# Five splitting copies of the query and key planes: from GpSimd to ScalarE, inside the first two softmax groups

**Trace summary.** How to read it: one execution, slowest core, us unless ns; L and a number is a source line. 1 busy time by engine, 2 the same in 40 slices (tenths; PEclk the granted TensorE clock), 3 DMA queues, 4 the chain that set the end, 5 groups by cost and what they waited for, 6 DMA issues and landing times. The chain is left out here.

```text
span 1204.2 us, 25196 instructions
## 1 busy us (share of the span) xinstructions
PE 1080.4 (90%) x9412; PEld 472.4 (39%) x9412; DVE 978.6 (81%) x1938; ACT 769.9 (64%) x1461; POOL 592.7 (49%) x615
## 2 busy tenths in 40 slices
PE   6199899899499999999999999999998889899993
PEld 6066566565141222222222222222222256466753
DVE  5766966575979999999999999999997675876641
ACT  3063232532368999999989999899999835222220
POOL 4046788765468611100013357455520177678886
PEclk7589999999598999999999999999999988999997
DMA  8024456448614220212111122111310135345543
GB/s 268 31 82 94 90 115 136 82 114 193 151 37 123 58 62 22 60 43 61 36 30 43 43 61 54 30 43 43 96 45 7 26 97 123 81 90 107 111 101 29
DMA packets 93072, 93.84 MB, mean 78 GB/s; under 512 B 14684, under 2 KB 70236, under 8 KB 92920
## 3 DMA queue, kind: packets, MB, share of 16 engines
q1 hardware_dynamic: 70424, 75.46, 22.3%
q0 software_dynamic: 22528, 16.79, 10.0%
HBM read 64.02 MB, written 30.13 MB: 78 GB/s over the span
## 5 line engine op out<-in xcount | busy, mean ns | idle before, releaser
L1828 DVE TENSOR_REDUCE mx<-pA 128x2 f32<-128x1024 f32 x512 | 585.3, 1218 | 13.7 <-PE pA L1380 13.0
L1132 ACT ACTIVATE Pt<-pS 128x512 f32<-128x512 f32 x1024 | 556.3, 596 | 29.7 <-PE pS L1465 24.0
L1444 PE MATMUL pO<-Pt,Vst 128*16 128x256 f32 x4096 | 321.0, 385 | 12.8 <-ACT U L1123 12.8
L1027 ACT ACTIVATE Pt<-pS 128x512 f32<-128x512 f32 x128 | 76.4, 597 | 199.4 <-PE pS L1294 199.2
L622 POOL DMA_INDIRECT xg<-zd,idx x128 | 126.0, 985 | 156.4 <-DVE idx L1635 86.3
L1380 PE MATMUL pA<-Kst,Qst 48*128 48x512 bf16 x704 | 140.9, 397 | 20.1 <-DVE mx L1828 18.9
L1444 PEld LDWEIGHTS pO<-Pt,Vst 128*16 128x16 f32 x4096 | 68.0, 94 | 204.4 <-issue 106.3
L1465 PE MATMUL pS<-Qst,Kst 51*128 51x512 bf16 x704 | 138.5, 390 | 3.7 <-ACT Pt L1132 0.7
L1294 PE MATMUL pS<-Pt,wg 128*128 128x512 f32 x256 | 137.6, 620 | 4.1 <-DVE Pt L1662 2.0
L702 POOL TENSOR_TENSOR mparts<-mx,onesm 128x32 bf16<-128x32 f32 x16 | 4.0, 252 | 269.3 <-DVE mx L1833 213.0
L1305 PEld LDWEIGHTS pA<-wd,Pt 128*128 128x128 f32 x960 | 114.5, 193 | 17.1 <-issue 16.3
(11 more groups left out here) (223 smaller groups left out, 1188.4 us busy)
## 6 DMA issues: line engine op xcount, KB each, us to landing
wg<-w_gate_dram SPq DMA_DIRECT2D x32, 256.0 KB
wu<-w_up_dram SPq DMA_DIRECT2D x32, 256.0 KB
wd<-w_down_dram SPq DMA_DIRECT2D x32, 256.0 KB
qk<-parts SPq DMA_DIRECT2D x64, 96.0 KB, 2.4
Kst<-qk SPq DMA_DIRECT2D x132, 32.0 KB
zd<-Z SPq DMA_DIRECT2D x8, 512.0 KB, 3.8
vp<-pair SPq DMA_DIRECT2D x4, 1024.0 KB, 4.6
Vst<-vp SPq DMA_DIRECT2D x16, 256.0 KB
```

The source lines that it names most:

```text
L1132: S.activation(Pt[:, s % 4, j, r * 512:(r + 1) * 512], pS[:, bank_of(k, 4 * s + 2 * j + r), :], ACT.Exp, scale=SCALE).then_inc(s_exp, 1)
L1444: last = M.matmul(pO[32 * h:32 * h + 16, cols], Vst[k][:, s % 8, h, :], Pt[:, s % 4, h // 2, (h % 2) * 512 + 256 * a:(h % 2) * 512 + 256 * ...
L1828: V.reduce_max(mx2[:, k, 2 * j:2 * j + 2, c, half], pA[ring[q, a] % 2][:, :, :], AX.X).then_inc(s_Ar, 1)
```

**Old kernel.**

- median of 3 executions: 1205.72 us (1202.9 to 1206.15)
- profiled execution: 1206.15 us, span 1204.2 us, mean granted clock of TensorE 0.945
- busy over the span: PE 1080.4 us (90%), DVE 978.6 (81%), ACT 769.9 (64%), POOL 592.7 (49%)
- exponentials (L1132): 1024 activations, 556.3 us busy, 596 ns mean
- maxima over scores (L1828): 512 reductions, 585.3 us busy, 1218 ns mean

**Task.**

```python
x = x + 0.5 * _L0_ffn_ref(_layernorm(x), gate_w, w_gate, w_up, w_down)
x = x + _L0_attn_ref(_layernorm(x), Wq, bq, Wk, bk, Wv, bv, Wo, bo)
x = x + 0.5 * _L0_ffn_ref(_layernorm(x), gate_w, w_gate, w_up, w_down)

# in _L0_attn_ref
q = _apply_3d_rope(heads(hidden_states @ Wq + bq), f_ids, h_ids, w_ids, d_dim)
k = _apply_3d_rope(heads(hidden_states @ Wk + bk), f_ids, h_ids, w_ids, d_dim)
attn = softmax(einsum('bhqd,bhkd->bhqk', q, k) * scale)
ctx = einsum('bhqk,bhkd->bhqd', attn, v)
return ctx.transpose(0, 2, 1, 3).reshape(B, N, D) @ Wo + bo
```

**Patch.** The five copies that GpSimd made as multiplications by one (`own_part`: middle of plane 5, high and middle of planes 6 and 7) are made by ScalarE, as activations of form `high` and `middle`, between the exponentials of group 0 (after steps 8, 9, 13 and 15) and of group 1 (after step 2). GpSimd's subtractions stay on GpSimd; in its order `maxima(1)` now comes after `lowest(5)`, `add_products(7)` and `rest(6)`, and `lowest(6)`, `rest(7)` and `lowest(7)` come after `maxima(1)`. ScalarE's wait for all eight planes ahead of the first result of group 1 is gone.

```diff
-            def own_part(u, i, ready):
-                a = pairs[u][i]
-                pool.wait_ge(*ready)
-                if i == 0:
-                    pool.wait_ge(s_partst[u % 2], 128 * (u // 2))
-                GP.tensor_tensor(parts[:, u % 2, i, :].rearrange("p (a n) -> p a n", n=P), a.rearrange("p (a n) -> p a n", n=P),
-                                 ones[:, :].unsqueeze(1).to_broadcast([P, N // P, P]), ALU.mult).then_inc((s_hi, s_mid)[i], 1)
-
@@ gpsimd, ahead of the groups
             product(7, 0)
             rest(5)
             product(7, 1)
-            own_part(5, 1, (s_rest, 6))
             lowest(5)
-            own_part(6, 0, (s_roped, 7))
+            add_products(7)
             rest(6)
-            maxima(1)
-            own_part(6, 1, (s_rest, 7))
-            lowest(6)
-            add_products(7)
-            own_part(7, 0, (s_roped, 8))
-            rest(7)
-            own_part(7, 1, (s_rest, 8))
-            lowest(7)
             pool.wait_ge(s_wr, 1)
@@ gpsimd, for q in range(1, NQ)
-                if q > 1:
-                    maxima(q)
+                maxima(q)
+                if q == 1:
+                    lowest(6)
+                    rest(7)
+                    lowest(7)
                 if q <= B:
                     add_bias(q - 1)
@@ scalar, result(q, half)
-                if (q, half) == (1, 0):
-                    act.wait_ge(s_parts, 2 * B)
@@ scalar, group(q), at the end of step s
+                    if q == 0 and s == 8:
+                        middle(5)
+                    if q == 0 and s == 9:
+                        high(6)
+                    if q == 0 and s == 13:
+                        high(7)
+                    if q == 0 and s == 15:
+                        middle(6)
+                    if q == 1 and s == 2:
+                        middle(7)
```

**Effect.** Change in run time: +0.75%.

The changed kernel takes 1213.52 us (median, 1212.56 to 1214.47) against 1205.72 us (1202.9 to 1206.7) before: a ratio of 1.0075, 95% interval 1.0058 to 1.0092, so 7 to 11 us slower. The prediction had 1210.7 us and a range up to 1213.5.

A forecast was written before the change was run, and what follows sets the result against it. The prediction took VectorE to bound the attention groups (36.95 of 37.00 us busy), ScalarE right behind (36.02). Copies 3.3 us plus wait 1.7 us made 5.0 us slower: 1210.7 us, range 1207.5 to 1213.5.

The forecast's parts named there:

- Direction, and what bounds the stage: Attention groups: VectorE bounds, ScalarE right behind, relieving GpSimd saves nothing; slower by over 0.3% given chance 0.72.
- The copies: ScalarE, first two attention groups: five copies at 0.94 us, 4.7 in all, leave 3.3 us after spare time and buffers.
- 1.4 us that spare time and buffers would hide: ScalarE's freedom over about one and a half groups (0.9 us) and VectorE's backlog in two buffers (0.5 us).
- The chain to the late maxima: GpSimd, group 0: plane 5's middle copy ends near 387.9; subtraction, addition, subtraction follow; maxima from about 394.5 instead of 390.36.
- The price of the wait: Turning of the maxima in group 0: TensorE, and behind it VectorE and ScalarE, stand still 1.5 to 2 us, counted 1.7.

The follow-up runs named there:

- The kernel with the 0.50 us wait: Changed kernel with maxima(1) moved between add_products(7) and rest(6), copies left on ScalarE; 1209.39 us against 1205.65 for the kernel before, ratio 1.0029.

**Why the prediction was wrong: it priced the wait, not the clock behind it.**

The main cause of the slowdown is that two things came together in the first two groups of attention. Five copies of 0.94 us went onto ScalarE, which is busy 36.02 of 37.00 us in an ordinary group, and they cost 3.98 us. And the maxima of group 1, which TensorE turns (transposes) in group 0, came late on GpSimd, so that TensorE waited 2.42 us and then ran some 6 us at its lower clock; that cost 4.87 us. The sum is 8.85 us, from the first exponential of group 0 to the copy of the maxima in group 1 (65.42 us before, 74.27 after in the profiled execution; 73.48 in a second one). The timed medians differ by 7.8 us, where 5.0 us had been forecast. A half-step below is two activations of 128x512 on ScalarE, with the scores, the maxima and the products that belong to them; a group has 32.

- **Direction, and what bounds the stage: right.** The prediction read from the busy times that VectorE (36.95 of 37.00 us) and ScalarE (36.02) have almost nothing to spare, and that taking work off GpSimd brings nothing. With the maxima in time and the five copies left out altogether, the kernel took 1205.85 us against 1206.29 before, ratio 1.000 (0.9988 to 1.0013).
- **The copies: nearly right, somewhat too cheap.** The prediction took 4.7 us of work, less 1.4 us that spare time and buffers would hide, so 3.3 us. With the copies in place and the maxima in time that interval was 3.97 us longer than without the copies: only 0.7 us were hidden. The timed cost of that kernel over the one before was a ratio of 1.0024 (1.0015 to 1.0034).
- **The chain to the late maxima: right.** The middle copy of plane 5, now made by ScalarE, releases GpSimd, and two subtractions and an addition run ahead of the maxima. The prediction had TensorE turning them near 396 us, 31.8 us after the first exponential at 364.16; measured it was 31.81 us.
- **The price of the wait: wrong, and this is the step that failed.** The prediction took 1.7 us, the length of the standstill alone. Moving only the maxima ahead in the changed kernel, with all copies left in place, gave back 4.87 us. Some 2.3 us of this is the later turning (31.81 against 29.47 us after the first exponential). At ScalarE's copy of the turned maxima, where the prediction counted its 1.7 us, the delay is 1.76 us (32.16 against 30.40), so the standstill itself was sized well; the rest of the 2.3 us shows right behind that copy. The other part, about 2.5 us, is the clock, which the prediction had at nothing: the granted clock is 0.51 over the 6 us behind the turning. From that copy on, ScalarE's next three half-steps start at distances of 2.06, 1.96 and 1.89 us; in a kernel with the same copies, where TensorE waited only 0.50 us for the maxima and the clock stayed at 1.00, the distances were 0.95, 1.09 and 1.09 us. That is 2.8 us, or 2.6 us counted from the turning. It stayed lost: that kernel's interval was 4.53 us shorter, of which 1.93 us are its earlier turning.
- **The wait alone is enough at this place.** With all copies on GpSimd as before and only the maxima moved two operations back, TensorE waited 2.52 us, the clock fell to 0.59 in the 4 us behind it, and the interval grew by 3.91 us; the time rose by a ratio of 1.003 (1.0015 to 1.0046). There 2.45 us were the later turning and 1.46 us the rest.

With the measured sizes the sum is 4.0 + 2.3 + 2.5 = 8.8 us. The prediction's 5.0 lacks the clock altogether, 0.6 us of the wait and 0.7 us of the copies.

The sign of it was in the profile before. Group 0 begins with some steps at the lower clock, which comes right behind a wait of TensorE of 1.11 us, and two half-steps there show ScalarE idle for 0.87 us each where it is otherwise hardly idle:

```profile
363.23 0.39 PE L1380 MATMUL pA<-Kst,Qst 48*128 48x512 bf16 x2 [1.11 <-DVE mx L1828]
```

```profile
350.00:362.10 12.10, 12.10 (x49) 4.99 (x49) 9.68 (x9) 7.60 (x17) 9.36 (x5) 1.00 0.25 91
...
364.00:365.00 1.00, 0.64 (x4) 0.21 (x4) 1.00 (x2) 1.00 (x3) 0.63 (x1) 0.69 1.02 387
...
370.00:373.00 3.00, 3.00 (x22) 0.41 (x16) 2.32 (x2) 1.56 (x3) 2.86 (x3) 0.50 0.68 147
```

```profile
371.34 1.08 ACT L1132 ACTIVATE Pt<-pS 128x512 f32<-128x512 f32 x2 [0.87 <-PE pS L1465]
373.29 1.08 ACT L1132 ACTIVATE Pt<-pS 128x512 f32<-128x512 f32 x2 [0.87 <-PE pS L1465]
```

The last two rows are what a half-step at the lower clock costs. Only the question whether a wait of 2 us in the middle of the group would bring it back was open, and the runs answer it: the granted clock was 0.54 to 0.59 over stretches of 4 to 8 us at and behind waits of 2.22 to 2.52 us in all four executions that had one, and 1.00 behind none and behind one of 0.50 us. The Trainium skill, in "TensorE: Matmul & The Clock Gate", section "What's actually happening", says that the clock has two states, 1.2 and 2.4 GHz, and that a monitor sets it by how busy the engine has been recently; the rows around this turning agree, with these clocks behind the long and the short waits.

What stays open is which waits bring the fall. At the turning in group 0 no run shows one between 0.50 and 2.22 us, and elsewhere in the traces the length alone does not decide: the 1.11 us ahead of group 0 were followed by the lower clock, while in the run with only the maxima late a wait of 3.40 us ahead of attention (212.65 to 216.05 us) left it at 1.00, within the wait and over the 10 us behind it. Open is also why the fall was earlier and longer in the changed kernel. There the clock fell some 1.6 us into the wait and was back at about 410.9 us; where only the maxima were late it fell 0.7 us behind the wait and was back after 3.4 us. The traces show one difference ahead of the wait: in the changed kernel TensorE had already stood idle for 0.74 and 0.71 us, each time for an exponential that came behind one of the added copies. The kernel with the 0.50 us wait had nearly the same two gaps (0.74 and 0.72 us) and kept its clock, so they alone do not bring the fall; what they add to it is not shown.

**What to carry to other kernels.**

When work moves to another engine, follow the order of the engine it left: GpSimd was relieved, but it now stood in order behind a copy that came late, and the small operation that others wait for was behind large ones that nobody needed yet. Placing that operation one or two places earlier gave back 4.53 and 4.87 us of the 8.85. And price a wait of TensorE in a full stage with its clock as well, as a case that can come, and not as a certain one: read what a step costs at the lower clock from any stretch of the same trace that has it, here 0.87 us per half-step.

**What the runs showed of the hardware that was not expected.**

A small VectorE operation on two SBUF inputs waited out a whole GpSimd operation. The combination of the row maxima (128x32, `mx<-mx`) takes 0.19 to 0.20 us in all 16 groups of the kernel before. In the changed kernel it took 2.12 us; the DVE row, and the POOL row of the same moment, which ends at 401.48 us:

```profile
399.40 2.12 DVE L1826 TENSOR_TENSOR mx<-mx 128x32 f32<-128x32 f32 x1
```

```profile
399.12 2.36 POOL L688 TENSOR_TENSOR U<-U 128x1024 f32<-128x1024 f32 x1
```

In the kernel where TensorE waited 0.50 us it was the same, 2.11 us. With all copies on GpSimd and only the maxima moved back it began later within a GpSimd operation and took 0.88 us, from 386.66 us; that operation ended at 387.48. Where GpSimd was free at that moment it took 0.19 us. The Trainium skill, in "SBUF — State Buffer", section "SBUF: two separate sides", says that a VectorE operation with two SBUF inputs and a GpSimd operation that reads SBUF exclude each other on a shared port pair for a whole instruction; these rows agree. The row maxima over `pA`, which read PSUM, kept their 1.14 us beside the same GpSimd operations. On the path the delay cost nothing here, as GpSimd was not free for the maxima any earlier.
